# A decoder layer: turns of two output groups and one projection placed ahead of a branch, constants awaited later

### Which function is being tuned?

```python
    x = x + _L0_attn_ref(_layernorm(x, axis=-1), Wqkv, Wout, Wpos, coeffs)     # 16 heads of 16, bias by distance
    x = x + _L0_xattn_ref(_layernorm(x, axis=-1), ctx_768, w_q, w_k, w_v, w_out, b_out)
    x = x + _L0_ffn_ref(_layernorm(x, axis=-1), w_gate_w, w_gate_b, W1, b1, W2, b2)
    # self-attention: out = softmax(q k^T * scale + pos_bias) v ; return out @ Wout^T
    # feed-forward: top 2 of 8 gates per token, then each expert takes its best 512 of 1024 tokens
```

### Which lines change?

Ahead of the branch TensorE now turns groups 0 and 1 (four banks) and does the first half of group 0's projection, and ScalarE copies the turned groups. The fillers (`WARM_BRANCH`) are gone. Inside the branch the same turns, copies and half projection are done once more, since its body overwrites `o_all`. VectorE waits for `ffn_const` ahead of the routing instead of right behind the branch.

```diff
-WARM_BRANCH, WARM_MASK = 24, 16
+WARM_MASK = 16
...
+        FIRST_TURNS = [(0, 0), (0, 1), (1, 0), (1, 1)]
...
             act.wait_ge(pv_done, (STEPS * UNITS + 1) * TPB)
             heads(1)
+            turned_group("oT", 0)
+            turned_group("oT", 1)
             act.wait_ge(general_known, 1)
             with act.If(act.value_load(general[0:1, 0:1], min_val=0, max_val=1) > 0):
...
+                for i, (k, c) in enumerate(FIRST_TURNS):
+                    act.wait_ge(g_out_turned, i + 1)
+                    act.activation(lnT[:, c, k * 512:(k + 1) * 512], bank(index["oT", (k, c)]), ACT.Copy).then_inc(g_out_copied, 1)
             for kind, k in plan:
-                if kind in ("oT", "norm2T", "norm3T"):
+                if kind in ("norm2T", "norm3T") or (kind == "oT" and k > 1):
                     turned_group(kind, k)
...
+            def turn_heads(b_, k, c):
+                for i in range(4):
+                    last = pe.transpose(b_[:, i * P:(i + 1) * P], o_all[:, 4 * k + i, DH + c * P:DH + (c + 1) * P], ident[:, :])
+                return last
+            def project(b_, n):
+                for i in range(2):
+                    for c in range(CC):
+                        last = pe.matmul(b_[:, i * D:(i + 1) * D], lnT[:, c, (2 * n + i) * P:(2 * n + i + 1) * P],
+                                         woT[:, c, :], start=(c == 0), stop=(c == CC - 1), skip_group_check=True)
+                return last
+            pe.wait_ge(finished, STEPS * UNITS + 1)
+            end(turn_heads(job(pe, "oT", (0, 0)), 0, 0))
             turn(STEPS * (UNITS // 2) + 1, 1)
-
+            for k, c in FIRST_TURNS[1:]:
+                end(turn_heads(job(pe, "oT", (k, c)), k, c))
             pe.wait_ge(worst_done, 1)
             pe.transpose(ps[0:1, 0, 0:P], worst[:, 0:1], ident[:, :]).then_inc(worst_turned, 1)
-            keep_warm(ps[:, 3, :], WARM_BRANCH)
+            taken(pe, index["oT", (0, 1)])
+            end(project(job(pe, "wo", 0), 0))
             pe.wait_ge(general_known, 1)
             with pe.If(pe.value_load(general[0:1, 0:1], min_val=0, max_val=1) > 0):
+                taken(pe, index["oT", (1, 1)])
...
+                for k, c in FIRST_TURNS:
+                    turn_heads(bank(index["oT", (k, c)]), k, c).then_inc(g_out_turned, 1)
+                pe.wait_ge(g_out_copied, 2)
+                project(bank(index["wo", 0]), 0).then_inc(g_projected, 1)
+                pe.wait_ge(g_out_copied, 4)
             for kind, k in plan:
                 if kind == "oT":
-                    for c in range(CC):
-                        turn4("oT", (k, c), [(o_all[:, 4 * k + i, DH + c * P:DH + (c + 1) * P], ident, i * P) for i in range(4)])
+                    for c in range(CC if k > 1 else 0):
+                        end(turn_heads(job(pe, "oT", (k, c)), k, c))
                 elif kind == "wo":
                     taken(pe, index["oT", (k, 1)])
-                    for n in range(2 * k, 2 * k + 2):
...
+                    for n in range(max(2 * k, 1), 2 * k + 2):
+                        end(project(job(pe, "wo", n), n))
...
+                dve.wait_ge(g_projected, 1)
...
-            dve.wait_ge(ffn_const, 1)
             for kind, k in plan:
                 if kind == "wo":
...
+            dve.wait_ge(ffn_const, 1)
             lane = r_s[:, 12:13].bitcast(I32)
```

More of the change, by code:

```diff
@@ L261, in decoder_layer @@
             sem(f"general_{n}") for n in "rows in v qk add max maxout row exp pv heads turned fin step".split())
+        g_out_turned, g_out_copied, g_projected = sem("g_out_turned"), sem("g_out_copied"), sem("g_projected")
         stored = [sem(f"stored{i}") for i in range(4)]
```

### What does the profiler show before the change?

One profiled execution on the slowest core, in us unless ns is written; L12 is line 12 of the kernel. 1 busy time (PEld: TensorE's weight loads), 2 busy tenths in 40 slices (PEclk: granted clock), 3 DMA queues, 4 the chain that ended last, 5 costly groups with the idle time before them and its releaser, 6 DMA issues.

```text
span 598.4 us, 15189 instructions
## 1 busy us (share of the span) xinstructions
PE 562.7 (94%) x5606; PEld 331.1 (55%) x5608; DVE 454.8 (76%) x838; ACT 355.9 (59%) x454; POOL 266.2 (44%) x194
## 2 busy tenths in 40 slices
PE   8899997999999999999999989899999999968798
PEld 7784364444444444444444458457756778523486
DVE  3745615999999999999999946897797765678752
ACT  2644656999999999999999942233133332232000
POOL 3074654666666666666666644244235321000100
PEclk9999999999999999999999989999999999999899
DMA  9703547344444444454444002000000000000012
GB/s 241 232 20 106 184 156 224 126 142 128 136 135 145 145 147 144 145 146 147 147 144 147 32 4 73 2 0 1 0 2 2 0 0 2 1 0 1 10 61 71
DMA packets 30094, 53.05 MB, mean 89 GB/s; under 512 B 5900, under 2 KB 19004, under 8 KB 30060
## 3 DMA queue, kind: packets, MB, share of 16 engines
q1 hardware_dynamic: 28752, 52.36, 28.0%
q10 hardware_dynamic: 1308, 0.25, 0.3%
HBM read 43.88 MB, written 8.72 MB: 88 GB/s over the span
## 4 chain that ended last, share of the span: by engine, by line
PE 32%; SPq 31%; issue 15%; DVE 10%; DMA 6%; POOL 3%; ACT 2%; POOLq 1%; DVEq 0%; ACTq 0%
SPq L441 27%; PE ps L1081 6%; PE ps L1093 6%; PE ps L941 5%; PE ps L1135 5%; DMA side<-d_bound 3%; PE ps L966 2%; DMA big<-in_L_xattn_w_v_dram 2%; PE ps L984 2%; SPq L451 2%; SPq L446 2%; PE ps L827 1%; DVE st L1179 1%; DVE xn_f L1203 1%; PE ps L923 1%
## 5 line engine op out<-in xcount | busy, mean ns | idle before, releaser
L1284 DVE TENSOR_TENSOR ring<-ps,side 128x1024 f32<-128x1024 f32 x192 | 226.4, 1217 | 29.1 <-PE ps L966 26.8
L768 ACT ACTIVATE ring<-ring 128x1024 f32<-128x1024 f32 x192 | 192.6, 1056 | 3.9 <-DVE ring L1284 2.7
L578 POOL TENSOR_TENSOR ring<-ring,xn_f 128x1024 f32<-128x1024 f32 x64 | 153.6, 2400 | 89.0 <-ACT ring L763 89.0
L966 PE MATMUL ps<-side 97*32 97x512 bf16 x2048 | 139.7, 380 | 9.2 <-DMA side<-d_bound 4.4
L984 PE MATMUL ps<-ring,v_st 128*32 128x256 f32 x2048 | 133.2, 379 | 0.4 <-ACT ring L768 0.3
L984 PEld LDWEIGHTS ps<-ring,v_st 128*32 128x32 f32 x2048 | 61.3, 109 | 51.8 <-ACT ring L768 1.6
L966 PEld LDWEIGHTS ps<-side 97*32 97x32 bf16 x2048 | 47.1, 95 | 74.9 <-DVE ring L1284 15.8
L763 ACT ACTIVATE ring<-ps 128x1024 f32<-128x1024 f32 x64 | 64.9, 1014 | 2.8 <-PE ps L966 2.8
L635 POOL TENSOR_TENSOR ring<-ring,x_s 128x1024 f32<-128x1024 f32 x16 | 30.5, 1903 | 78.1 <-DVE x_s L1351 78.1
L796 ACT ACTIVATE ring<-ring 128x1024 f32<-128x1024 f32 x16 | 16.9, 1058 | 76.9 <-DVE ring L1380 76.9
L1093 PE MATMUL ps<-xvw,ring 128*128 128x256 f32 x256 | 57.9, 380 | 0.6 <-ACT ring L675 0.6
(11 more groups left out here) (205 smaller groups left out, 652.3 us busy)
## 6 DMA issues: line engine op xcount, KB each, us to landing
side<-d_line SPq DMA_DIRECT2D x16, 832.0 KB, 11.2
xn_f<-d_eline SPq DMA_DIRECT2D x16, 576.0 KB, 12.1
d_k<-side SPq DMA_DIRECT2D x8, 384.0 KB, 2.5
d_q<-ring SPq DMA_DIRECT2D x8, 384.0 KB, 2.6
side<-d_q SPq DMA_DIRECT2D x32, 96.0 KB
side<-d_k SPq DMA_DIRECT2D x32, 96.0 KB
xt<-in_x_dram SPq DMA_DIRECT2D x4, 512.0 KB, 12.6
side<-d_q SPq DMA_DIRECT2D x32, 64.0 KB
```

The source lines that it names most:

```text
L578: pool.tensor_tensor(r_, r_, eslab[:, u // 2, jt * P:jt * P + S], ALU.mult).then_inc(factor_done, 1)
L768: act.activation(r_, r_, ACT.Exp).then_inc(exp_done, 1)
L966: last = pe.matmul(ps[32 * c:32 * c + 32, 2 * slot_of[gi] + q, :], st_k[0:STACK, u, jt * P + 32 * c:jt * P + 32 * c + 32], st_q[0:STACK, u ...
L1284: dve.tensor_tensor(ring[:, g % TPB, :], ps[:, 2 * slot_of[g]:2 * slot_of[g] + 2, :].rearrange("p a b -> p (a b)"), slab[:, u // 2, at:at ...
```

### What were the times without the change?

| what | value |
|---|---|
| time, median of 3 (lowest to highest) | 604.66 us (602.88 to 605.23) |
| profiled execution: time, span | 600.12 us, 598.4 us |
| PE busy (TensorE matmul) | 562.7 us, 94% |
| DVE busy (VectorE) | 454.8 us, 76% |
| ACT busy (ScalarE) | 355.9 us, 59% |
| POOL busy (GpSimd) | 266.2 us, 44% |
| granted TensorE clock, whole span | 0.994 |

### What happened to the run time?

Run time went down by 1.1%.

The changed kernel took 596.35 us, the median of four runs (594.24 to 601.80), against 604.38 us for the kernel before in the same set (602.88 to 605.23). The ratio is 0.9886, with a 95% interval of 0.9849 to 0.9924. The kernel is faster by about 1%.

A forecast was written before the change was run, and what follows sets the result against it. With VectorE's wait removed, TensorE's projections were taken to bound the kernel: they end at 366.4, VectorE's add at 367.0, second norm 5.1, logits 372.4 instead of 378.05. So 604.7 - 5.4 = 599.3 us, between 597.6 and 601.8.

The forecast's parts named there:

- VectorE's wait lay on the path that sets the end: Behind the branch, VectorE idles 10.4 us for GpSimd's feed-forward constants, and that wait is on the path setting the end.
- the first projection was long finished: Behind the branch, the first projection is long finished while VectorE sits idle for 10.4 us.
- TensorE's projections become the limit: Behind the branch, TensorE's projections become the limit, so about half of the 10.4 us is kept: 5.4 us.
- TensorE's restart 1.5 us behind the flag: Behind the branch, TensorE goes on with the other half projection (1.86 us) from about 355.0.
- the gain reaches the end: Behind the logits, stages follow data, so the gain of 5.4 us should reach the end: 599.3 us.
- price for a fall of the clock: Around the branch, a fall of the granted clock like the earlier 0.86 and 0.90 would cost about 2 us of gain.
- way to a slower kernel: Without fillers TensorE stays at 1.2 GHz until the logits, its 17 us double, about 616 us; slower had chance 0.04.
- TensorE's five pieces: Behind the branch, half projection 1.86, turns 1.04, pair 3.72, turns 1.04, pair 3.72: from about 355.0 to 366.4.
- new waits: In the sum of the gain, a little is allowed for new waits, leaving 5.4 us.

The follow-up runs named there:

- second median: The changed kernel measured again in a second set with no edit, against the kernel before: 598.84 us, median of seven runs, ratio 0.9915.

### Why the direction was right and the time too high

**The main cause.** Two limits held the logits back, the second nearly as late as the first: VectorE's wait for GpSimd's constants, 10.4 us behind the flag that decides the branch, and TensorE's work behind the branch. The change lifts both, and the stretch from the last weighted product of the self-attention to the first logits falls from 27.76 to 21.2 us, in two profiled executions of the changed kernel. Each alone gives next to nothing: with the wait moved and TensorE's order left as it was the stretch was 26.90 us (ratio of times 0.9986, 0.9960 to 1.0012), and with the turns and the half projection ahead of the branch but the wait left in place 27.98 us (ratio 1.001, 0.9985 to 1.0036). Step by step from the kernel before: the wait moved gives 0.86 us; the 24 filler matmuls out as well, -0.09; two groups' turns ahead of the branch, 4.09; the half projection ahead too, 1.71. The sum is 6.57 us. Each kernel of these steps was profiled once (the changed one twice), and what a step is worth holds for this order of steps.

**The clock is in the largest of these steps.** In the kernel before the granted clock was 0.86 and 0.90 in the windows around the flag, with TensorE busy for 2.48 of 4.50 us ahead of it and fillers behind. With the wait moved and the fillers out the clock was at 0.50 in a window of 4 us, and the 16 turns took 3.47 us in place of 1.78; the projection pair behind them was slowed too, 4.13 us to the next turns against 3.53 with the turns ahead of the branch. Putting the turns ahead saves 3.47 + 0.60 = 4.07 us of that, nearly all of the 4.09 us measured: 1.78 is the work, some 2.3 the clock. With the turns ahead the clock was 1.00 in every window around the branch. The share of the clock hangs on the fillers going first. Taken in one step, fillers out and turns ahead, the 4.00 us are 1.77 us of turns and 2.06 us by which the fillers, run in part at the lower clock (0.50 from 357.5 to 359.0 us), held TensorE past the point where it can go on (3.54 us behind the flag with them, 1.48 in the changed kernel); 0.17 us are left over. The Trainium skill's "TensorE: Matmul & The Clock Gate", under "Wait — 56ns, not 53.3ns?", puts the time from one matmul's start to the next at the columns over 1.2 GHz when cold and over 2.4 GHz, plus a small fixed part, when warm. The trace agrees in the ratio, 3.47 against 1.78 us being a factor of 1.95, and not in the size: a turn of 128 columns in float32 took 0.217 and 0.111 us here, about twice the 106.7 and 55.6 ns that the Trainium skill gives there for 128 columns.

**Point by point.** The prediction said that VectorE's wait lay on the path that sets the end: right, the gain is gone with the wait put back. Its remark that the first projection was long finished while VectorE idled holds for the last part of that time only: the first pair starts 5.1 us behind the flag (358.61 against 353.50), and with only the wait moved VectorE still waited for 7.3 us for its first half. That made the first add 3.1 us earlier, and 0.86 us of it reached the logits, as the last add ahead of the second norm then waited for TensorE (0.97 us). It said that TensorE's projections become the limit behind it: right, 24 fillers put into the changed kernel held TensorE for 2.62 us and made the stretch 2.24 us longer. It put TensorE's restart 1.5 us behind the flag: measured, 1.48 us (356.68 to 358.16). It forecast that the gain reaches the end: from the logits on it took 220.35 us before and 220.12 after, and 220.1 to 221.6 in all eight profiled executions. Its price for a fall of the clock, about 2 us, is near the 2.3 us worked out above; the fall did not occur. Nor did its way to a slower kernel, TensorE at 1.2 GHz until the logits for want of fillers: the clock was 1.00, and with fillers out and the turns left behind the branch it was back at 1.00 in the window from 362 to 363 us, 16 us ahead of the logits.

**The steps that missed.** The mechanism held; two terms of the sum were mis-sized, and the gain came out at 6.55 us in place of 5.4. The first is the term for TensorE's five pieces from the second half projection to the third pair, put at 1.86 + 1.04 + 3.72 + 1.04 + 3.72 = 11.4 us. From the start of the first to the start of what followed them they took 10.46 us (358.16 to 368.62). The prediction added the busy times of the rows, but each group's busy time runs on past the start of the next: eight turns are shown with 1.04 us and the next group starts 0.88 us after them (359.96 to 360.84), a pair with 3.62 and 3.45 us (360.84 to 364.29). Both pairs and the half were also taken from the one row of 3.72 us; the other pairs of that trace have 3.62. The Trainium skill says in "Perfetto Trace Analysis", under "Tensor Engine Instruction (MATMUL, LD_WEIGHTS)", that the end of a TensorE instruction is estimated from its size and a delay for SBUF, not observed. The trace agrees, with 0.16 and 0.17 us of overlap in the two examples. The second miss is about 0.25 us taken off the gain for new waits; none showed beyond the waits for the projections, which the sum holds already. The time from the flag to the logits came out at 18.10 us in place of 18.9. That is 0.8 us of gain, the 0.25 us are more of it, and the flag came 0.1 us sooner after the last weighted product: 1.15 us in all.

**The range.** The forecast was 599.3 us with a range down to 597.6, and the first median was 596.35, 2.95 us under the forecast. Of these, 1.15 us are the two terms and the flag, 0.3 us the kernel before, which took 604.38 us in that set and not 604.7, and 1.5 us are the place of four runs in their spread. The kernel before had been seen in three runs by then, within 2.4 us of one another; 24 later runs of it spread from 599.93 to 607.93, and eleven of the changed kernel from 594.24 to 601.80. Most of that spread arises ahead of the change: in eight profiled executions, which do the same work up to there, the last weighted product ended between 350.3 and 357.0 us. Something of it shows in windows of the start, the first from the kernel before, the second from the one after:

```profile
20.00:28.00 8.00, 6.11 (x50) 5.27 (x50) 5.43 (x28) 5.69 (x14) 0.00 (x0) 1.00 0.68 241
```

```profile
20.00:28.00 8.00, 8.00 (x43) 7.36 (x43) 3.51 (x12) 4.39 (x12) 0.00 (x0) 0.58 0.73 257
```

The granted clock was 1.00 in one and 0.58 in the other, and the first scores came at 95.2 and 98.0 us. In all eight executions the clock of this window was 1.00 in the three with the turns behind the branch, with first scores at 95.2 to 97.0 us, and 0.58 to 0.89 in the five with the turns ahead of it, with first scores at 97.1 to 100.5. That the clock makes the start late is not shown, nor whether the changed code has a part in it. The times leave little room for that: with the changed order and the wait put back, where the stretch was 0.22 us longer than before, the median of ten runs was 0.53 us above that of the kernel before. Taking the 6.55 us of the stretch from the 604.49 us of 24 runs gives 597.9 us, inside the range, as was the second median of 598.84. Why the first four runs lay lower than that was not settled by any run. Their difference of 8.0 us to the kernel before is more than the trace accounts for, but their interval, 0.9849 to 0.9924, holds the 0.989 that 6.55 us would give, so they do not show a second cause.

### What carries over to other kernels?

When a wait is taken off one engine, work out when every other engine would have let the same consumer start; here, with the first limit gone, the second let the logits start only 0.86 us sooner, and only the change that lifted both paid. Fill a gap in which a decision is pending with work that is needed anyway: here it took the place of 24 fillers, and the clock stayed at 1.00. Cost a row of matmul groups from start to start, not by adding their busy times, and set the range of a forecast by the spread of many runs.

### What did the runs show of the hardware?

The fillers did not prevent the fall of the clock. In the kernel before the clock was at 0.86 and 0.90 around the flag with 24 fillers in place, and those took 4.02 us (352.81 to 356.83) where the same 24 took 2.62 us in the changed kernel at 1.00. Behind them it was back at 1.00 and the 16 turns took 1.78 us; with the fillers left out they took 3.47 us at 0.50. And the fall did not go by the idle time just ahead of the work: 1.93 us of idle in front of the projections, with the turns ahead of it, left the clock at 1.00, while in the kernel before gaps of 0.51 and 1.41 us were followed by the lower one.
